# A residual image loaded in two transfers in place of sixteen

## The diff under test

The residual's 2 MB are loaded in two transfers of 1 MB (channels 0 to 15, channels 16 to 31), each with one semaphore, in place of eight groups of four channels with two transfers each (even rows, odd rows) and one semaphore per group. The waits ahead of each half are the same.

```diff
+        res_half = [xr[:, :, :].rearrange("p a b -> p (a b)"), dt[:, :, :].rearrange("p a b -> p (a b)")]
...
-        s_xr = [sem(f"s_xr{k}") for k in range(NF)]
+        s_xr = [sem(f"s_xr{k}") for k in range(2)]
...
             def load_res(n, k):
 
-                if k == 0:
+                if k == 1:
+                    sp.wait_ge(s_lo1, min(NPH * (n + 2), NPH * B))
+                else:
                     sp.wait_ge(s_rc, n + 1)
-                if k == 4:
-                    sp.wait_ge(s_lo1, min(NPH * (n + 2), NPH * B) if isinstance(n, int) else NPH * (n + 2))
-                c0 = CB * k
-                for h in range(2):
-                    frm = x[n, c0:c0 + CB, h::2, :].rearrange("c h w -> h c w") if isinstance(n, int) else \
-                        x[bass.ds(n, 1), c0:c0 + CB, h::2, :].rearrange("a c h w -> h (a c) w")
-                    sp.dma_start(res[k][h:P:2, :].rearrange("p (c w) -> p c w", c=CB), frm).then_inc(s_xr[k], 16)
+                frm = x[n, CB * 4 * k:CB * 4 * (k + 1)].rearrange("c h w -> h c w")
+                sp.dma_start(res_half[k].rearrange("p (c w) -> p c w", w=W), frm).then_inc(s_xr[k], 16)
...
-                            for k in range(NF):
+                            for k in range(2):
                                 load_res(b - 1, k)
...
-            for k in range(NF):
+            for k in range(2):
                 load_res(B - 1, k)
...
             def residual(n):
                 for f in range(NF):
-                    dve.wait_ge(s_xr[f], 32 * (n + 1))
+                    dve.wait_ge(s_xr[f // 4], 16 * (n + 1))
```

## The program it belongs to

```python
def _L0_conv_ref(x, wq, bq, wk, bk, wv, bv, wb, bb):
    q = _conv2d(x, wq, bq, 1)
    k = _conv2d(x, wk, bk, 1)
    v = _conv2d(x, wv, bv, 1)
    bias = _conv2d(x, wb, bb, 3)
    attn = jnp.einsum('bchw,bcjw->bchj', q, k) / 16.0 + bias
    a = jax.nn.softmax(attn, axis=1)
    return jnp.einsum('bchw,bcjw->bchj', v, a)

# x: (16, 32, 128, 128) float32; _gn: group norm with 16 groups
x = x + _L0_conv_ref(_gn(x), ...)      # the "residual" is this x
x = x + _L1_conv_ref(_gn(x), ...)      # rfft2, 32 x 16 modes mixed over channels, irfft2
```

## Where the time went without the edit

| | |
|---|---|
| time, median of 3 | 2482.22 us (2475.25 to 2487.33) |
| the profiled execution: its time, its span | 2479.11 us, 2477.1 us |
| busy: PE, DVE, ACT | 89%, 69%, 39% of the span |
| DMA | 540.78 MB, mean 218 GB/s |
| residual pieces to `xr`: count, size, issue to landing (median) | 128, 128 KB, 6.1 us |
| residual pieces to `dt`: the same | 128, 128 KB, 2.9 us |
| fills `dd<-src`: the same | 512, 660 KB, 4.5 us |
| one step of `residual` (L902), mean | 0.75 us |
| granted TensorE clock, mean of the span | 0.949 |

### Profiler output for the unedited kernel

The page is one execution under the profiler, slowest core; times in us unless marked ns, Lnnn a source line. Parts: engine busy times, 40 slices in busy tenths (PEclk is TensorE's granted clock), DMA queues, the critical chain, the costliest instruction groups (busy, mean ns, idle before and its releaser), DMA issues.

```text
span 2477.1 us, 104273 instructions
## 1 busy us (share of the span) xinstructions
PE 2196.8 (89%) x48272; PEld 2092.2 (84%) x48272; DVE 1719.8 (69%) x2918; ACT 956.4 (39%) x1409; POOL 95.7 (4%) x133
## 2 busy tenths in 40 slices
PE   1998999999999999899999999999999999615997
PEld 1998999899998989898999999999999999515553
DVE  6468686868686877777687868686877783615544
ACT  1444444344343534343444444444343443100542
POOL 0000000000000000000000000000000000000000
PEclk6999999999999999999999999999999999758888
DMA  2647565656656574748484756665656556396699
GB/s 74 251 184 261 201 230 212 228 196 230 230 202 231 186 264 177 266 169 289 162 277 165 267 197 232 225 235 213 228 214 228 214 197 228 79 235 189 206 350 308
DMA packets 264203, 540.78 MB, mean 218 GB/s; under 512 B 50592, under 2 KB 184416, under 8 KB 259296
## 3 DMA queue, kind: packets, MB, share of 16 engines
q1 hardware_dynamic: 263776, 534.21, 62.4%
HBM read 118.90 MB, written 69.21 MB: 76 GB/s over the span
## 4 chain that ended last, share of the span: by engine, by line
PE 77%; DVE 8%; DMA 6%; SPq 4%; issue 4%; ACT 1%; DVEq 0%; POOL 0%; ACTq 0%
PE ps L1228 35%; PE ps L1194 19%; PE ps L1267 5%; PE ps L1243 5%; PE ps L1256 5%; PE ps L1390 4%; DVE st L755 3%; DMA xr<-in_x 3%; PE ps L1278 2%; PE ps L1382 1%; SPq L333 1%; SPq L285 1%; DMA dd<-src 1%; DVE sc L902 1%; SPq L444 1%
## 5 line engine op out<-in xcount | busy, mean ns | idle before, releaser
L1228 PE MATMUL ps<-wbo_s,dd 128*128 128x96 f16 (+2 forms) x5120 | 578.4, 198 | 24.5 <-issue 24.5
L1194 PE MATMUL ps<-wqg_h,dd 128*128 128x96 f16 x4096 | 547.4, 206 | 47.4 <-DMA dd<-src 33.5
L1228 PE MATMUL ps<-wbo_l,dd 128*128 128x96 f16 (+2 forms) x5120 | 578.2, 198 | 10.8 <-issue 10.6
L1228 PE MATMUL ps<-wbo_h,dd 128*128 128x96 f16 (+2 forms) x5120 | 578.4, 198 | 0.0
L1194 PE MATMUL ps<-wqg_s,dd 128*128 128x96 f16 x4096 | 548.0, 207 | 7.2 <-issue 7.2
L1194 PE MATMUL ps<-wqg_l,dd 128*128 128x96 f16 x4096 | 547.6, 206 | 0.0
L1228 PEld LDWEIGHTS ps<-wbo_s,dd 128*128 128x128 f16 x5120 | 474.2, 98 | 27.7 <-issue 27.6
L1228 PEld LDWEIGHTS ps<-wbo_l,dd 128*128 128x128 f16 x5120 | 471.7, 98 | 12.6 <-issue 12.6
L1228 PEld LDWEIGHTS ps<-wbo_h,dd 128*128 128x128 f16 x5120 | 478.0, 98 | 0.0
L1194 PEld LDWEIGHTS ps<-wqg_h,dd 128*128 128x128 f16 x4096 | 408.7, 100 | 47.8 <-issue 47.8
L1228 PE MATMUL ps<-wbe_l,dd 128*128 128x64 f16 (+1 forms) x5120 | 437.7, 186 | 1.4 <-issue 0.9
(11 more groups left out here) (140 smaller groups left out, 3501.1 us busy)
## 6 DMA issues: line engine op xcount, KB each, us to landing
dd<-src SPq DMA_DIRECT2D x512, 660.0 KB, 4.5
x_scratch<-sc SPq DMA_DIRECT2D x60, 512.0 KB, 6.1
xin<-in_x SPq DMA_DIRECT2D x32, 608.0 KB, 7.4
xin<-in_x SPq DMA_DIRECT2D x32, 560.0 KB, 7.0
xr<-in_x SPq DMA_DIRECT2D x128, 128.0 KB, 6.1
dt<-in_x SPq DMA_DIRECT2D x128, 128.0 KB, 2.9
qkvb<-x_scratch SPq DMA_DIRECT2D x8, 2048.0 KB, 10.3
out<-qkvb SPq DMA_DIRECT2D x16, 1024.0 KB, 10.6
```

Source lines behind the costliest of these rows:

```text
L1194: last = mm(ps[:, 2 * k + j, i * T3:(i + 1) * T3], dd[:, at + t:at + t + W], wqg[part][:, ph, :], start=(ph == 1 and i + part == 0), stop= ...
L1228: last = mm(dst, dd[:, at + t:at + t + W], mov, start=start, stop=True, skip_group_check=True)
```

## On the chip

The edit cost 2.0% of the run time.

The kernel became slower: 2528.84 us (median of 4, 2524.18 to 2536.73) against 2480.93 us (median of 4), a ratio of 1.0199 with a 95% interval of 1.0178 to 1.0221, some 48 us. The profiled execution took 2524.18 us, its span is 2522.1 us, 45.0 us more than before.

What follows compares the result with a forecast made beforehand. The prediction took TensorE to set the time where the change acts, waiting on VectorE's residual steps. From 2482 us it added 29 us over 15 images and took off 2 us at the tail: 2509 us, range 2488 to 2530.

Steps and rivals of the forecast that it cites:

- The main cause: At VectorE's first residual step: it now waits for 1 MB, not for two pieces of 128 KB.
- the fourteen saved issues: On SyncE's queue: fourteen issues of about 0.64 us removed, some 9 us per image, worth nothing in the body.
- 3.4 us later: At an image's first residual step: 2.6 us for the missing 768 KB plus 0.8 us for the issue, 3.4 us in all.
- a longer issue: At the load of the residual's first megabyte: the longer issue may add 0.8 us to the wait.
- 15 images: Over the body: 9 images that waited at 2.2 us and 6 that didn't at 1.5 us, 29 us.
- Part of it comes back: Over an image's eight residual steps: 9.7 us with gaps shrinks to 8.3 us; net loss 2.2 or 1.5 us.
- gain of 2 us at the tail: After the last image: the weights behind the last residual may start some 2 us sooner.

## Looking back

### Why the prediction was right in its direction and too small

The change replaces sixteen loads of 128 KB of an image's residual by two of 1 MB. The forecast was 2509 us, slower by some 27 us; the kernel became slower by 48 us (ratio 1.0199, 1.0178 to 1.0221). That is at the edge of the forecast range of 2488 to 2530 us: 2528.84 us as measured, and 2531.6 us if the ratio is applied to the 2482.22 us from which the forecast started.

**The main cause**, which the forecast had: VectorE's first residual step needs 256 KB (4 of 32 channels) and now waits for the whole first megabyte. With the sixteen transfers kept and only the waits made that coarse, the kernel took 2533.62 us, a ratio of 1.0198: the entire loss. With eight transfers of 256 KB, each waited for by its own step, it took 2478.62 us, a ratio of 0.9982 (0.9962 to 1.0002). So at equal waits neither the size of a transfer nor the joining of even and odd rows made a difference that these intervals show; what is waited for does. VectorE's wait for the residual rose from 10.8 to 42.6 us, and TensorE, which needs the emptied bank, waited 41.3 us for it where it had waited 18.3 us.

**The forecast held that the fourteen saved issues are worth nothing while the images are worked through: right.** TensorE's waits on the fills behind the residual were 33.5 us before and 33.4 us after, although the issue of the second megabyte now holds SyncE's queue for a median of 6.76 us.

**The forecast let the first residual step come 3.4 us later: too much.** That was 2.6 us for the missing 768 KB at 301 GB/s and 0.8 us for a longer issue. Measured over 14 images it was 34.6 / 14 = 2.5 us; the bytes alone give it. Nothing had shown the 0.8 us: the issue of the first 1 MB transfer took 0.72 us in the median, that of a 128 KB piece 0.65 us. I had also counted 15 images; in the last of the body no loads of a next image stand ahead in the queue, and the first step came 8.47 us after the reciprocal before and after.

**"Part of it comes back": this is the step that failed.** The forecast held that the eight residual steps, spread over 9.7 us with gaps, would close up to 8.3 us once all data was there, and so put the net at 2.2 us for an image that had waited (3.4 less 1.4 would be 2.0) and 1.5 us for one that hadn't. Nothing came back: the steps took 8.58 us on average before (14 images) and 8.95 us after. The 9.7 us were read from image 7 alone, and its gaps were no missing data. After its first step VectorE waited for TensorE and for no transfer (start us, us, what, the idle time before it and what ended it):

```profile
1142.99 0.75 DVE L902 SCALAR_TENSOR_TENSOR sc<-ps,dsc,xr 128x512 f32<-128x512 f32 x1 [1.38 <-PE ps L1256]
1144.70 0.75 DVE L902 SCALAR_TENSOR_TENSOR sc<-ps,dsc,xr 128x512 f32<-128x512 f32 x1 [0.96 <-PE ps L1256]
```

And TensorE was slow there because of its clock. These rows of the kernel before are the eight steps of image 6, those of image 7, and 2 us within the latter (length, busy us of PE, PEld, DVE, ACT, POOL; clock, DMA share, GB/s):

```profile
1011.40:1019.50 8.10, 6.99 (x74) 6.68 (x75) 6.06 (x9) 0.00 (x0) 0.00 (x0) 1.00 0.81 255
1140.10:1149.70 9.60, 8.54 (x72) 8.23 (x73) 5.93 (x9) 0.00 (x0) 0.00 (x0) 0.82 0.81 265
1142.00:1144.00 2.00, 2.00 (x12) 2.00 (x11) 0.75 (x1) 0.00 (x0) 0.00 (x0) 0.50 0.73 212
```

Over the first 15 images of the kernel before, the steps took 8.0 to 8.4 us in the eight with a clock of 0.99 or 1.00 in them, and 9.3 to 9.7 us in the five with 0.80 to 0.82. The first eight had nothing to give back. In the other five VectorE waited for no transfer after its first step, so earlier data would not have helped.

**What the forecast left out is the clock.** TensorE stands still longer in the attention product, and its granted clock falls from 1.00 (2.4 GHz) to 0.50 (1.2 GHz) more often. Over 14 image periods (from one softmax reciprocal to the next) the time at half clock, worked out from the granted clocks of the rows, went from 29 to 86 us, and TensorE was busy 1752.5 us in place of 1734.1 us with the same matmuls. Some of the slow time lies where nothing waits for the residual. These rows of the kernel after are of the stretch from the end of image 3's residual to the next reciprocal, and of 8 us within it:

```profile
641.20:757.90 116.70, 111.10 (x2686) 109.94 (x2684) 83.91 (x148) 53.46 (x81) 5.96 (x8) 0.97 0.54 196
...
670.00:678.00 8.00, 8.00 (x96) 8.00 (x95) 3.67 (x7) 3.40 (x5) 0.00 (x0) 0.57 0.19 69
```

The same stretch of the kernel before:

```profile
626.80:739.60 112.80, 107.97 (x2681) 106.56 (x2679) 83.96 (x149) 53.39 (x81) 5.95 (x8) 1.00 0.57 206
```

For 8 us the clock was at 0.57 on average, and the stretch took 3.9 us more. That happened in three images in a row, 10.3 us in all; the other eleven such stretches together were 1.9 us shorter. So the loss of the 14 periods, 48.1 us, is 34.6 us of a later first step, 5.1 us of slower steps and 8.4 us outside the residual. That the clock is the reason of the last two was read from the traces and not isolated by a run. Over all eight kernels that were measured, a later first step goes with more time at half clock: 86 to 111 us with it at 12.2 to 12.4 us after the reciprocal, 61 us at 10.8 us, 18 to 40 us at 9.9 to 10.0 us.

What tips the clock in one image and not in another stays open. In the kernel before, TensorE waited 2.53 us for the first residual step of image 6 and kept 1.00, and 2.07 us in image 7 and fell. And here is the same work, 10 us of it from 25 us after the end of image 4's residual, in the kernel before (first two rows) and in the kernel after, with nearly the same busy time ahead of the fall:

```profile
784.20:789.20 5.00, 3.78 (x50) 3.67 (x47) 3.63 (x12) 1.23 (x2) 0.00 (x0) 1.00 0.69 249
789.20:794.20 5.00, 5.00 (x142) 5.00 (x142) 2.30 (x3) 3.54 (x6) 0.00 (x0) 1.00 0.03 10
```

```profile
803.70:808.70 5.00, 3.77 (x40) 3.66 (x37) 3.62 (x12) 1.07 (x2) 0.00 (x0) 0.81 0.67 240
808.70:813.70 5.00, 5.00 (x45) 5.00 (x45) 2.15 (x2) 0.89 (x2) 0.00 (x0) 0.50 0.01 5
```

**The size came out as near as it did partly by luck.** The first step was put too late and the clock was put at nothing. Without the time that was to come back, the forecast's own 3.4 us in each of the 14 images would give 47.6 us, close to the 48.1 us measured; but that would be 13 us too much for the first step and nothing for the 13.5 us of slower steps and of the stretches outside the residual.

**The forecast's gain of 2 us at the tail, after the last image: right in size.** In the first 11 us after the last reciprocal the queue moved 238 GB/s in place of 168 GB/s, the last piece of the mixing weights was in VectorE's hands 51.7 us after the reciprocal in place of 54.2 us, and from that reciprocal to the end the kernel was 2.7 us shorter (331.1 against 333.8 us), although that image's residual ended 2.6 us later. With the sixteen transfers kept and only the waits made coarse that last stretch took 334.0 us, nearly as before, so the gain goes with the fewer transfers.

The Trainium skill, "DMA: Bandwidth & Descriptors", section "Rules for kernel authors", recommends 1 MiB or more per transfer for the highest bandwidth. The traces here agree at the tail, where the DMA engines were busy to only 0.57 with the small pieces (168 to 238 GB/s). They do not in a full queue: 5 us of one image had 337 GB/s with 128 KB and 332 GB/s with 1 MB, and there the measurement decides.

The Trainium skill, "Perfetto Trace Analysis", section "DMA Optimizations", says that splitting DMAs may let some of them start sooner, and that the whole task may finish sooner by it if the DMA engines are generally idle. Here the split, with a wait for each piece, is worth 2% although the engines were busy to 0.96 in the stretch where the residual moves, so idle engines were not needed there.

### What to carry to other kernels

A transfer, and the wait for it, should be no larger than what its first consumer needs, when that consumer works in pieces and the data comes just in time: the price is the missing bytes over the queue's rate, once for each image, on whichever chain waits. Look at who waits for the first byte, not at the number of issues; issues saved on a queue that nobody waits for are worth nothing. And before counting on slack in one iteration, look at what ended each gap and at the granted clock in it, and take an average over all iterations: here the gaps were a slow clock, which no earlier data fills. Where TensorE is made to stand still longer, expect some time on top for its clock.

### What the runs showed that I had not expected

- The second of two 1 MB transfers held SyncE's queue for a median of 6.76 us (1.71 to 7.49 us), while the first took 0.72 us. In the kernel with only the second half as one transfer the same instruction took 0.71 us. TensorE's waits on the fills issued behind it were no longer for it (33.4 and 33.7 us, 33.5 us before).
- The profile counts 211465 packets in place of 264203 with two 1 MB transfers, 237834 with one of them, but 262154 with eight of 256 KB and 261129 with four of 512 KB. So only kernels with 1 MB transfers have fewer, and so larger, packets, and at the same busy share of 0.96 these moved no more bytes a second.
- A wait that is taken away at one step can come back at a later one: with the first half in pieces the fifth step waited 25.4 to 29.1 us in all for the second megabyte; with both halves as one transfer each, no such wait is in the list.
